# C rows issued right behind B rows, and the pieces of a permutation tile fetched over three steps

## The edit

SyncE issues C of step g-1 directly after B of step g, then the count piece, and then the find pieces. The four find pieces of tile i+1 are no longer all issued 3 steps after the step of find i, but 3, 4, 4 and 5 steps after it. Nothing else is altered: the same loads, buffers, waits and computation.

```diff
-FIND_RELOAD, COUNT_RELOAD = 3, 3
+COUNT_RELOAD = 3
+
+
+def find_reload(i, h):
+    return FIND_AT[i] + (3, 4, 4, 5)[h]
...
         for g in range(UNITS * STEPS_PER_UNIT):
             load_b(g)
+            if g:
+                load_c(g - 1)
             if not again:
-                for i in range(EARLY_TILES, NEYE - 1):
-                    if FIND_AT[i] + FIND_RELOAD == g:
-                        for h in range(PIECES):
-                            load_eye(sp, PIECES * (i + 1) + h)
                 p = COUNT_AT.get(g - COUNT_RELOAD)
                 if p is not None and p + COUNT_RING < NEYE * PIECES:
                     load_count(sp, p + COUNT_RING)
-            if g:
-                load_c(g - 1)
+                for i in range(EARLY_TILES, NEYE - 1):
+                    for h in range(PIECES):
+                        if find_reload(i, h) == g:
+                            load_eye(sp, PIECES * (i + 1) + h)
         load_c(UNITS * STEPS_PER_UNIT - 1)
```

## What the kernel has to compute

```python
x1 = jnp.einsum('ij,bcj->bci', spiral_eye, x.reshape(B, C, H * W)).transpose(0, 2, 1)   # 4096 tokens, 256 channels
x2 = jnp.flip(x1, axis=1)
# _mamba(layernorm(x1)) and _mamba(layernorm(x2)), each:
x, z = jnp.split(u @ in_proj, 2, axis=-1)
x = jax.nn.silu(depthwise_conv(x))                    # 512 channels, 4 taps
dt, Bs, Cs = jnp.split(x @ x_proj, [dtr, dtr + ds], axis=-1)
delta = jax.nn.softplus(dt @ dt_w + dt_b)
def step(h, inp):                                     # 16 states a channel
    dA = jnp.exp(dtt[:, :, None] * A)
    h = h * dA + (dtt * xt)[:, :, None] * Bt[:, None, :]
    return h, jnp.einsum('bds,bs->bd', h, Ct)
y = (ys + x * D) * jax.nn.silu(z)
m = y @ out_proj
out1 = jnp.einsum('ij,bcj->bci', despiral_eye, m1.transpose(0, 2, 1))
out2 = jnp.einsum('ij,bcj->bci', despiral_r_eye, m2.transpose(0, 2, 1))
out = jnp.einsum('oc,bchw->bohw', conv_w, jnp.concatenate([out1, out2], axis=1)) + conv_b
```

## Where the time went without the edit

| what | value |
|---|---|
| measured, three runs | 2095.49 us median (2090.8 to 2141.29) |
| the profiled execution | 2077.57 us, span 2075.7 us on core 1 |
| busy share: GpSimd, VectorE, ScalarE, TensorE | 85%, 83%, 73%, 72% |
| busy us: GpSimd, VectorE | 1756.3, 1724.9 |
| mean ns of one: L1065, L1124 into PSUM, L1130 | 4535, 1275, 673 |
| DMA, mean rate over the span | 240 GB/s; q1 takes 76.0% of the 16 engines' span |
| median us from issue to landing: `bc_scr` rows, spiral, despiral pieces | 6.7, 9.0, 8.7 |

### One profiled run, no edit

One profiled execution on the slowest core, in us unless ns is written; L12 is line 12 of the kernel. 1 busy time (PEld: TensorE's weight loads), 2 busy tenths in 40 slices (PEclk: granted clock), 3 DMA queues, 4 the chain that ended last, 5 costly groups with the idle time before them and its releaser, 6 DMA issues. The chain is left out here.

```text
span 2075.7 us, 26751 instructions; the slowest of 8 cores (2049.2 to 2075.7 us)
## 1 busy us (share of the span) xinstructions
PE 1488.1 (72%) x8290; PEld 1010.0 (49%) x8290; DVE 1724.9 (83%) x1915; ACT 1523.6 (73%) x3302; POOL 1756.3 (85%) x706
## 2 busy tenths in 40 slices
PE   1666687767868676786877768777877767696672
PEld 1233555545555454555555545545555544555462
DVE  0068888989888998988999888979999988989992
ACT  3467677777777778787777869778787868787660
POOL 0078699888998989899998989989999989899993
PEclk9878797888978888897888889798888889799785
DMA  9769778788788878769888898879889899977442
GB/s 265 236 185 282 229 228 248 237 248 281 219 266 236 255 247 255 236 196 268 273 260 282 253 270 267 255 227 283 268 266 279 257 256 242 264 228 239 160 135 77
DMA packets 150543, 501.18 MB, mean 241 GB/s; under 512 B 20560, under 2 KB 30032, under 8 KB 150384
## 3 DMA queue, kind: packets, MB, share of 16 engines
q1 hardware_dynamic: 132240, 472.90, 76.0%
q10 hardware_dynamic: 14304, 20.06, 2.8%
q0 software_dynamic: 3840, 6.32, 1.2%
HBM read 484.53 MB, written 14.68 MB: 240 GB/s over the span
## 5 line engine op out<-in xcount | busy, mean ns | idle before, releaser
L1065 POOL TENSOR_TENSOR arena<-arena 128x2048 f32<-128x2048 f32 x256 | 1161.0, 4535 | 164.4 <-PE y_ps L638 106.5
L1124 DVE TENSOR_TENSOR_SCAN da_ps<-da_ps,arena 128x512 f32<-128x512 f32 x728 | 906.0, 1275 | 80.1 <-ACT da_ps L943 75.1
L943 ACT ACTIVATE da_ps<-arena 128x512 f32<-128x512 f32 x1024 | 688.6, 686 | 25.1 <-ACT arena L750 7.1
L638 PE MATMUL y_ps<-arena 128*128 128x128 f32 x4096 | 561.4, 294 | 101.1 <-POOL arena L1017 97.8
L638 PEld LDWEIGHTS y_ps<-arena 128*128 128x128 f32 x4096 | 509.4, 152 | 215.1 <-POOL arena L1017 113.9
L1130 DVE TENSOR_TENSOR arena<-da_ps,arena 128x512 f32<-128x512 f32 x728 | 468.9, 673 | 101.9 <-DMA arena<-bc_scr 101.6
L1124 DVE TENSOR_TENSOR_SCAN arena<-da_ps,arena 128x512 f32<-128x512 f32 x296 | 370.2, 1262 | 19.2 <-ACT da_ps L943 19.0
L1017 POOL TENSOR_TENSOR arena<-arena 128x512 f32<-128x512 f32 (+1 forms) x256 | 369.8, 1445 | 6.6 <-ACT arena L804 6.6
L587 PE MATMUL g_ps<-arena 128*128 128x512 f32 x512 | 282.8, 698 | 114.0 <-DVE arena L1103 105.0
L781 ACT ACTIVATE arena<-arena 128x1024 f32<-128x1024 f32 x192 | 201.6, 1050 | 75.4 <-DMA arena<-spiral_dram 55.0
L597 PE MATMUL g_ps<-arena 128*128 128x512 f32 x512 | 235.8, 605 | 15.6 <-ACT arena L725 15.4
(11 more groups left out here) (81 smaller groups left out, 1288.9 us busy)
## 6 DMA issues: line engine op xcount, KB each, us to landing
arena<-bc_scr SPq DMA_DIRECT2D x512, 512.0 KB, 6.7
arena<-spiral_dram SPq DMA_DIRECT2D x256, 512.0 KB, 9.0
arena<-despiral_dram SPq DMA_DIRECT2D x128, 512.0 KB, 8.7
tok_scr<-arena ACTq DMA_DIRECT2D x16, 512.0 KB, 7.1
xt_scr<-arena ACTq DMA_DIRECT2D x8, 512.0 KB, 10.4
arena<-xt_scr ACTq DMA_DIRECT2D x8, 512.0 KB, 6.7
arena<-in_proj_dram SPq DMA_DIRECT2D x2, 512.0 KB, 15.5
arena<-out_proj_dram SPq DMA_DIRECT2D x2, 512.0 KB, 12.3
```

The source lines that it names most:

```text
L638: m = nc.tensor.matmul(sums_at(q, b % KH), hb[g % RING][:, b, q * P:(q + 1) * P], ident, is_transpose=True, start=False, stop=last, skip_g ...
L943: nc.scalar.activation(da_ps[:, b], delta(n, k), ACT.Exp, scale=a_neg[n // NCH][:, k, st:st + 1]).then_inc(da_ready, 1)
L1065: nc.gpsimd.tensor_tensor(hb[g % RING].rearrange("p (s k) t -> p s k t", s=2), both, rows_b, ALU.mult).then_inc(bu_ready, 1)
L1124: nc.vector.tensor_tensor_scan(h, da_ps[:, b], hb[g % RING][:, b], where[:, st, k:k + 1], ALU.mult, ALU.add).then_inc(scanned, 1)
```

## Measured

The edit cost 2.5% of the run time.

The kernel became slower: 2143.24 us median (2138.84 to 2151.6) against 2093.14 us before, a ratio of 1.0251 with a 95% interval of 1.0206 to 1.0296. The profiled execution took 2141.78 us.

The account below looks back on a forecast made before the run. The prediction took GpSimd and VectorE together to bound the kernel in the scan, with the time in their stalls. From 2095 us it took 40 us returned and added 5 us charged: 2060 us, range 2022 to 2096 us.

Parts of the forecast that it names:

- the gain of 40 us: In the scan: half of the 80 us of VectorE's stalls for C comes back, the rest lost to slack and next limits.
- the charge of 5 us: At TensorE's finds in the first six units: the last piece comes late, mostly hidden as ScalarE takes the result later; 5 us.
- Some 80 of the 101.6 us that VectorE waits for C go: VectorE's wait for C rows in the scan: with C ahead of the burst and the burst spread, 80 us disappear.
- a next limit: ScalarE and the DMA queue, at 240 GB/s on average, which a freed VectorE meets, so not all 80 us come back.
- 50 us of such wait: TensorE's wait for late last pieces in the first six units: about 20 finds with 2.5 us each, beside today's 37.6 us.
- The strongest way to the other side: Late fourth piece blocks TensorE, ScalarE's exponentials queue behind: 20 finds cost 5 us each, about 2115 us; slower by over 2%: 0.08.
- A term put at nothing: Units 7-16: the spread of the find pieces there, for which the forecast sum holds no cost.

## Looking back

### Why the prediction was wrong

I forecast 2060 us, 40 us returned by C rows that come in time and 5 us paid for late find pieces; the kernel took 2143.24 us against 2093.14 (ratio 1.0251, interval 1.0206 to 1.0296). Two terms of that sum failed, the gain of 40 us and the charge of 5 us.

**The main cause of the loss is the spread of the four find pieces over three steps.** With the new order and the pieces fetched at once, the kernel took 2089.9 us in each of two executions, the time of the kernel before (2086.52 to 2100.19 on the same chip). With the spread alone, in the old order, it took 2156.14 us, ratio 1.0323 (1.0256 to 1.0391). The changed kernel's step times, summed by phase in the mean of the cores, exceed those of the new order with the pieces at once by 29.6 us in the first unit (160.8 against 131.2), by 11.7 us in units 2-6 (615.3 against 603.6) and by 16.4 us in units 7-16 (1180.3 against 1163.9).

**"Some 80 of the 101.6 us that VectorE waits for C go": right.** That wait fell to 9.5 us in the profiled core, and to 14.8 us with the order alone. It was the place in the queue, not the size of the burst: with the spread alone it was 120.0 us.

**"Half of it, 40 us, comes back": failed.** At most 5 us came back: the new order with the pieces at once took 2089.9 us beside a median of 2094.7 us before, within the scatter. I had expected GpSimd's wait for TensorE's sums, 106.5 us, to shrink with VectorE's; it was 132.7 us. I had named ScalarE as a next limit, but let it take only half. The new order put ScalarE's own input, the count piece, behind C, and C behind a wait for GpSimd (SyncE's wait before C rose from 163.0 us to 322.4 us in the changed kernel). From the seventh unit on, where nearly every step has a count, VectorE's wait for C fell with the order alone from 40.6 to 1.6 us in the mean of the cores, ScalarE's wait for count pieces rose from 77.2 to 137.9 us, and VectorE's wait for ScalarE from 63.1 to 110.0 us: 103.7 us of VectorE's stall before, 111.6 us after. The units took 1163.9 us against 1153.8. Only in units 2-6, where a count comes every second step, was there a gain, 6.5 us. Issued ahead of C in the changed kernel, the count piece took 16 us out of units 7-16 (1180.3 to 1163.9 us) and brought the time to 2130.89 us, ratio 1.0171.

**"The late last piece is mostly hidden, I charge 5 us": the step that failed worst.** I read one place, a find in the fifth unit, four steps behind the one before, and took its spacing for that of all of the first six units. In the first unit finds come at steps 1, 3, 5, 7, 11 and 15: for three of the tiles they are two steps apart, so the last piece is issued three steps, not one, after the step of its find; TensorE, which ran about two steps behind SyncE (it made the find of step 87 at 803.1 us, and SyncE issued B of step 89 at 803.6 us, in the trace before), already wants it. Three finds then held TensorE up, and all others behind it: steps 4, 6 and 8 of the first unit grew from 10.1, 6.9 and 11.4 us to 20.3, 16.0 and 23.3 us. Fetching just these three tiles at once gave 28 us back in that unit (133.1 us) and brought the kernel to 2126.47 us, ratio 1.0144. In units 2-6, with the spacing that I had looked at, TensorE's wait for pieces rose from 0.0 to 47.7 us (mean of the cores). I had estimated 50 us of such wait beside a cost of 5 us; against the order alone those units lost 11.7 us. So the stall was sized well there and its price too low, and the unit with the closer spacing was missed.

The strongest way to the other side that I named, the late fourth piece blocking TensorE in order and ScalarE behind it, is what happened, in three finds of 9 to 12 us each and not in twenty of 5 us. In one of them the pieces let TensorE go on at 195.5, 202.2, 204.1 and 207.9 us; ScalarE stood 8.29 us for the find's result before it could make more exponentials, and GpSimd 16.03 us for the sums behind the find. The Trainium skill, page "PSUM — Partial Sum Buffer", section "Engine vs sequencer instructions", says that the queues of ScalarE, VectorE and GpSimd are strict FIFO and that matmuls start and complete in program order; this trace agrees, with the 8.29 us and the 16.03 us above.

**A term put at nothing: the spread in units 7-16.** I expected smoother transfers to help, or do nothing. With the new order and the spread kept only there, those units took 1180.1 us against 1163.9 us with the pieces at once, though the last piece is issued three steps ahead of its find and TensorE waits for none. The two kernels differ there by 15 us of VectorE's wait for ScalarE (124.9 against 110.0 us in the mean). Over units 7 to 14 the mean time from issue to landing of count pieces, where the traces have it, was 7.8 us in both; what differs is which of them are late. Sorted by the step within each eight, four pieces at once made one count piece late, that of the step after them (8.9 us to landing, against 7.8 us in that step with the spread); the spread made two late, those of the next two steps (8.3 and 9.5 us, against 7.3 and 8.4 us). While GpSimd was in these two steps, ScalarE's wait for count pieces was 82.4 us against 56.3 us, and VectorE's wait for ScalarE 27.6 us against 10.8 us in the mean (20.4 to 36.8 us on the single cores, against 5.3 to 14.9 us). These are single profiled executions, of two chips, and one schedule of these units gave 1180.3 us in one kernel and 1190.0 us in another; but all three kernels with the spread here and C ahead of the count piece took 1180 us or more. With the spread kept and the count piece ahead of C the units took 1163.9 us. In the old order, with the count piece ahead of C too but both behind the find pieces, the spread cost 38 us there (1191.9 against 1153.8 us), and VectorE's wait for C rose from 40.6 to 76.8 us. So the spread is paid by the loads behind the pieces, count pieces in the one order and C rows as well in the other.

With both repairs together, count ahead of C and the three close tiles at once, the kernel took 2093.92 us beside 2082.3 us of the kernel before, ratio 1.0039 (1.0007 to 1.007), so most of the loss is accounted for. Whether C rows in time can win anything is not shown: the order B, count, C, find with all four pieces at once, in which C stands ahead of the find pieces and the count piece ahead of C's wait for GpSimd, was not run. If its two savings in the step times added up (57.7 us for the pieces at once, 14.6 us for the count piece ahead of C), the scan would take 9 us less than before, by my estimate from the sums above.

### What to carry to other kernels

In a queue that issues in order, every load that is moved forward moves another back: list the consumers of all of them and their slack, not only that of the one with the large wait. Removing most of VectorE's wait for C of 101.6 us gained next to nothing here, since ScalarE's input became late in its place and its delay reached the same scan. When a load is spread over steps, compare its last issue with its first use at the densest place of the schedule, not at a typical one; here three of the 39 spread tiles cost 28 us, the 36 others together about as much.

### What the runs showed of the hardware that I had not expected

Spreading 2 MB of transfers over three steps instead of issuing them together did not shorten the landing of the rest. Over all cores the median time from issue to landing of B and C rows was 7.4 us in the kernel before and 7.8 us with the spread alone, which waited for C 120.0 us against 101.6; in the new order it was 6.2 us with the spread and 6.3 us without. It was their place ahead of the pieces that brought them sooner. An issue that waits for a buffer holds the loads behind it, also those whose own buffers are free: C rows waiting for GpSimd, 322.4 us in all against 163.0, made the count pieces late. One find piece held SyncE for most of 8.32 us without harm, since GpSimd, which frees the buffer of the next B row, started its product only at 215.96 us. By the Trainium skill, page "DMA: Bandwidth & Descriptors", section "Queues, rings and completion order", SyncE owns one ring on each of the same 16 DMA engines, and each engine consumes descriptors in ring order, though a later one may finish its write first. This trace agrees: the pieces issued at 194.49, 194.96 and 200.33 us landed at 202.19, 204.09 and 207.87 us, and of the 911 pairs of successive transfers of SyncE on that core 909 landed in the order of their issue.
